# A two-layer perceiver block on one core: the first weights of four stages are loaded in the normalisation before them

## The diff under test

Three small classes own the first weights of a stage, with their semaphores: `ProjectionWeights` (both attentions), `DeltaInputs` (delta stage) and `QueryWeights` (latent stage). Each is made before the normalisation, whose SyncE program runs its `load`; the stage then uses its buffers and waits on its semaphores. The output weights, the biases, the context rows and the rotary tables are still loaded in the stage. In the delta stage, SyncE's wait between the small loads and the two first head weights is gone. Each class has a `Mem` scope with semaphores that is closed after its stage.

```diff
-def attention_stage(nc, g, tag, wq, wk, wv, wo, kvT, kv_dram, bias, masked_score, prefetch=None):
+class ProjectionWeights:
+    def __init__(self, m, wk, wv, wq, kvT=None, kv_dram=None):
+        ...
+        self.loaded = {n: m.sem(f"loaded_{n}") for n in ("kv", "wk", "wv", "wq")}
+    def load(self, sp):
+        if self.kv_dram is not None:
+            for b in range(BATCH):
+                sp.dma_start(self.kvT[:, 0, b * SEQ:(b + 1) * SEQ], self.kv_dram[b, :, 0:SEQ]).then_inc(self.loaded["kv"], 16)
+        for n, buf in (("wk", self.wk), ("wv", self.wv), ("wq", self.wq)):
+            sp.dma_start(buf[:, :, :], self.dram[n].rearrange("(c p) n -> p c n", p=P)).then_inc(self.loaded[n], 16)
+
+def attention_stage(nc, g, tag, weights, wo, kvT, kv_dram, bias, masked_score, prefetch=None):
...
         def _(sp):
-            if kv_dram is not None:
-                for b in range(BATCH):
-                    sp.dma_start(kvT[:, 0, b * SEQ:(b + 1) * SEQ], kv_dram[b, :, 0:SEQ]).then_inc(loads["kv"], 16)
-            sp.dma_start(wk_sb[:, :, :], wk.rearrange("(c p) n -> p c n", p=P)).then_inc(loads["wk"], 16)
-            sp.dma_start(wv_sb[:, :, :], wv.rearrange("(c p) n -> p c n", p=P)).then_inc(loads["wv"], 16)
-            sp.dma_start(wq_sb[:, :, :], wq.rearrange("(c p) n -> p c n", p=P)).then_inc(loads["wq"], 16)
             if bias:
...
+class DeltaInputs:
...
+    def load(self, sp):
+        H, dram = self.H, self.dram
+        sp.dma_start(self.wab[:, :, :], dram["L0_attn_W_ab"].rearrange("(c p) n -> p c n", p=P)).then_inc(self.loaded, 16)
...
+        for h in range(2):
+            sp.dma_start(self.w[h][:, :, :], self.heads(h)).then_inc(self.w_loaded[h], 16)
...
-            sp.dma_start(wab[:, :, :], dram["L0_attn_W_ab"].rearrange("(c p) n -> p c n", p=P)).then_inc(loaded, 16)
...
-            sp.wait_ge(loaded, 80)
-            for h in range(2):
-                sp.dma_start(w[h][:, :, :], w_heads(h)).then_inc(w_loaded[h], 16)
...
+class QueryWeights:
...
+    def load(self, sp):
+        self.load_wq(sp, 0)
+        self.load_wkc(sp, 0)
...
-                load_wq(0)
                 load_rows(0, loaded[0])
-                load_wkc(0)
                 load_rows(1, loaded[1])
...
-        norm_stage(nc, g, "n1", 1e-5)
         with ExitStack() as c2:
+            mk = Mem(nc, c2, "kv0")
+            kv = mk.sb("ctxT", [P, 1, TOK])
+            weights = ProjectionWeights(mk, dram["L0_xattn_Wkv"][:, 0:D], dram["L0_xattn_Wkv"][:, D:2 * D],
+                                        dram["L0_xattn_Wq"], kv, dram["ctxT"])
+            norm_stage(nc, g, "n1", 1e-5, prefetch=weights.load)
+            attention_stage(nc, g, "l0x", weights, dram["L0_xattn_Wout"], kv, dram["ctxT"], None, FMIN)
...
-        norm_stage(nc, g, "n2", 1e-5)
-        delta_stage(nc, g, dram)
+        with ExitStack() as c2:
+            delta_inputs = DeltaInputs(Mem(nc, c2, "dnw"), dram)
+            norm_stage(nc, g, "n2", 1e-5, prefetch=delta_inputs.load)
+            delta_stage(nc, g, dram, delta_inputs)
...
-        norm_stage(nc, g, "n4", 1e-5)
-        latent_attention_stage(nc, g, dram)
+        with ExitStack() as c2:
+            query_weights = QueryWeights(Mem(nc, c2, "laq"), dram)
+            norm_stage(nc, g, "n4", 1e-5, prefetch=query_weights.load)
+            latent_attention_stage(nc, g, dram, query_weights)
...
-            norm_stage(nc, g, "n5", 1e-5)
...
+                norm_stage(nc, g, "n5", 1e-5, prefetch=weights.load)
```

More of the change, by code:

```diff
@@ L167, in _ @@
                 nc.scalar.copy(g.xT[:, :, t * P:(t + 1) * P], tp[t % 2][:, :, :]).then_inc(copied, 1)
-def attention_stage(nc, g, tag, wq, wk, wv, wo, kvT, kv_dram, bias, masked_score, prefetch=None):
+class ProjectionWeights:
+    def __init__(self, m, wk, wv, wq, kvT=None, kv_dram=None):
+        self.dram = {"wk": wk, "wv": wv, "wq": wq}
+        kc = wk.shape[0] // P
+        self.wk, self.wv = m.sb("wk", [P, kc, D]), m.sb("wv", [P, kc, D])
+        self.wq = m.sb("wq", [P, DC, D])
+        self.kvT, self.kv_dram = kvT, kv_dram
+        self.loaded = {n: m.sem(f"loaded_{n}") for n in ("kv", "wk", "wv", "wq")}
[6 more added lines that the diff above has]
+def attention_stage(nc, g, tag, weights, wo, kvT, kv_dram, bias, masked_score, prefetch=None):
     H, HD = 16, 32
@@ L197, in attention_stage @@
         m = Mem(nc, ctx, tag)
-        wq_sb, wo_sb = m.sb("wq", [P, DC, D]), m.sb("wo", [P, DC, D])
-        wk_sb, wv_sb = m.sb("wk", [P, KC, D]), m.sb("wv", [P, KC, D])
+        wq_sb, wk_sb, wv_sb = weights.wq, weights.wk, weights.wv
+        wo_sb = m.sb("wo", [P, DC, D])
         qT, kT = m.sb("qT", [P, DC, TOK]), m.sb("kT", [P, DC, TOK])
@@ L216, in attention_stage @@
         TOTAL = [bank[6 + i][:, SEQ:2 * SEQ] for i in range(2)]
-        loads = {n: m.sem(f"loaded_{n}") for n in ["kv", "wq", "wk", "wv", "wo", "bias"]}
+        loads = {n: m.sem(f"loaded_{n}") for n in ["wo", "bias"]}
+        loads.update(weights.loaded)
         masks = m.sem("masks")
@@ L499, in _, with __init__, heads, delta_stage @@
                     V.tensor_tensor(g.x[:, t, :], g.x[:, t, :], bo[:, :], ALU.add).then_inc(y_added, 1)
-def delta_stage(nc, g, dram):
+class DeltaInputs:
+    H, NS, TAPS = 16, 40, 4
+    def __init__(self, m, dram):
+        H = self.H
+        self.dram = dram
+        self.w = [m.sb(f"w{i}", [P, DC, 4 * P]) for i in range(2)]
+        self.scal = m.sb("scal", [P, H, self.NS])
+        self.wab = m.sb("wab", [P, DC, 2 * H])
+        self.dtb, self.alog, self.normw = m.sb("dtb", [P, H]), m.sb("alog", [P, H]), m.sb("normw", [P, P])
+        self.loaded = m.sem("loaded")
+        self.w_loaded = [m.sem(f"w_loaded{i}") for i in range(2)]
+    def heads(self, h):
+        return self.dram["L0_attn_W_heads"][bass.ds(h * D, D), :].rearrange("(c p) n -> p c n", p=P)
+    def load(self, sp):
+        H, dram = self.H, self.dram
+        sp.dma_start(self.wab[:, :, :], dram["L0_attn_W_ab"].rearrange("(c p) n -> p c n", p=P)).then_inc(self.loaded, 16)
+        sp.dma_start(self.dtb[:, :], dram["L0_attn_dt_bias"].partition_broadcast(P)).then_inc(self.loaded, 16)
+        sp.dma_start(self.alog[:, :], dram["L0_attn_A_log"].partition_broadcast(P)).then_inc(self.loaded, 16)
+        sp.dma_start(self.normw[:, :], dram["L0_attn_norm_w"].partition_broadcast(P)).then_inc(self.loaded, 16)
+        sp.dma_start(self.scal[:, :, 0:3 * self.TAPS], dram["L0_attn_conv"].rearrange("p (h n) -> p h n", h=H))\
+          .then_inc(self.loaded, 16)
+        for h in range(2):
+            sp.dma_start(self.w[h][:, :, :], self.heads(h)).then_inc(self.w_loaded[h], 16)
+def delta_stage(nc, g, dram, inputs):
     H, DK, DV, TAPS = 16, 128, 128, 4
@@ L524, in delta_stage @@
         m = Mem(nc, ctx, "dn")
-        w = [m.sb(f"w{i}", [P, DC, 4 * P]) for i in range(2)]
+        w, scal, wab = inputs.w, inputs.scal, inputs.wab
+        dtb, alog, normw = inputs.dtb, inputs.alog, inputs.normw
         wo = m.sb("wo", [P, H // 2, D])
-        scal = m.sb("scal", [P, H, NS])
         hs = [m.sb(f"hs{i}", [P, 2, NS]) for i in range(2)]
-        wab = m.sb("wab", [P, DC, 2 * H])
-        dtb, alog, expa = m.sb("dtb", [P, H]), m.sb("alog", [P, H]), m.sb("expa", [P, H])
+        expa = m.sb("expa", [P, H])
         ab = m.sb("ab", [P, NT, 2 * H])
@@ L533, in delta_stage @@
         cum, last_cum = m.sb("cum", [P, NT, H]), m.sb("last_cum", [P, NT, H])
-        normw = m.sb("normw", [P, DV])
         low = m.sb("low", [P, P])
@@ L584, in bank_k @@
             return 1 - j
-        loaded, wo_loaded = m.sem("loaded"), m.sem("wo_loaded")
+        loaded, wo_loaded = inputs.loaded, m.sem("wo_loaded")
         own, pool_own = m.sem("own"), m.sem("pool_own")
-        w_loaded = [m.sem(f"w_loaded{i}") for i in range(2)]
+        w_loaded = inputs.w_loaded
         front_own, norm_own = m.sem("front_own"), m.sem("norm_own")
@@ L605, in delta_stage @@
         block = ctx.enter_context(nc.Block())
-        def w_heads(h):
-            return dram["L0_attn_W_heads"][bass.ds(h * D, D), :].rearrange("(c p) n -> p c n", p=P)
         def pipeline(eng, turn):
@@ L637, in _ @@
                     sp.wait_ge(S["z_ps"], 2 * pair + (j - 1))
-                    sp.dma_start(w[j][:, :, :], w_heads(2 * pair + j)).then_inc(w_loaded[j], 16)
+                    sp.dma_start(w[j][:, :, :], inputs.heads(2 * pair + j)).then_inc(w_loaded[j], 16)
             for j in range(2):
@@ L2018, in _, with __init__, load_wq, load_wkc @@
                 c.link(V.tensor_tensor(g.x[:, t, :], g.x[:, t, :], sq[:, t, :], ALU.add))
-def latent_attention_stage(nc, g, dram):
+class QueryWeights:
+    def __init__(self, m, dram):
+        self.dram = dram
+        self.r1, self.r2 = m.sb("r1", [P, 2, D]), m.sb("r2", [P, 2, 384])
+        self.r1_loaded, self.r2_loaded = m.sem("r1_loaded"), m.sem("r2_loaded")
+    def load_wq(self, sp, G):
+        h = 2 * (G % 8)
```

(44 more changed lines are left out.)

## The computation

```python
x = x + _L0_xattn_ref(_layernorm(x), ctx_512, ...)   # causal attention, 16 heads of 32
x = x + _L0_attn_ref(_layernorm(x), ...)             # delta rule: convolution, scan, 16 heads of 128
x = x + _L0_ffn_ref(_layernorm(x), ...)              # 64 experts, top 8 of each token
x = x + _L1_xattn_ref(_layernorm(x), ctx_512, ...)   # latent attention over 4096 keys, rotary
x = x + _L1_attn_ref(_layernorm(x), ...)             # attention with biases, 16 heads of 32
x = x + _L1_ffn_ref(_layernorm(x), ...)              # ternary weights
```

```python
qp = q @ Wq.T; kv = latent_kv @ Wkv_expand.T                      # first attention
mixed = h @ W_qkv; beta = sigmoid(h @ W_b); a = h @ W_a           # delta rule
q_big = einsum('bshk,hkq->bshq', hidden_q @ Wq.T, w_kc_q)         # latent attention
kqv = x @ Wqkv + bqkv                                             # second attention
```

## Where the time went without the edit

| What | Value |
|---|---|
| median of 3 executions | 2746.2 us |
| profiled execution, its own time | 2747.86 us |
| span of the profile | 2746.1 us |
| TensorE matmul busy | 2454.1 us (89%) |
| VectorE busy | 1777.4 us (65%) |
| ScalarE busy | 1220.7 us (44%) |
| GpSimd busy | 1111.3 us (40%) |
| mean granted TensorE clock | 0.931 |
| queue of the SyncE-issued loads, share of 16 engines' span | 17.9% |

### One profiled run, no edit

How to read it: one execution, slowest core, us unless ns; L and a number is a source line. 1 busy time by engine, 2 the same in 40 slices (tenths; PEclk the granted TensorE clock), 3 DMA queues, 4 the chain that set the end, 5 groups by cost and what they waited for, 6 DMA issues and landing times. The chain is left out here.

```text
span 2746.1 us, 33873 instructions
## 1 busy us (share of the span) xinstructions
PE 2454.1 (89%) x11932; PEld 1770.3 (64%) x11932; DVE 1777.4 (65%) x3142; ACT 1220.7 (44%) x1632; POOL 1111.3 (40%) x795
## 2 busy tenths in 40 slices
PE   6699999999878699996799999999999999987746
PEld 3467887878763455553477777777777777763414
DVE  3466666667521444442788888888888888841777
ACT  4322222222110122221277777777777777780622
POOL 0111101111100345452376767777666666790002
PEclk9899999999759799998899999999999999997968
DMA  1200000100000899995400000000000000005000
GB/s 58 66 32 31 32 16 32 31 32 29 18 0 8 270 282 294 286 298 137 159 19 28 24 28 27 27 28 27 28 28 28 27 28 28 14 10 191 1 8 16
DMA packets 87685, 186.93 MB, mean 68 GB/s; under 512 B 12963, under 2 KB 32547, under 8 KB 87024
## 3 DMA queue, kind: packets, MB, share of 16 engines
q1 hardware_dynamic: 72864, 158.47, 17.9%
q0 software_dynamic: 14672, 26.50, 4.9%
HBM read 171.82 MB, written 21.50 MB: 70 GB/s over the span
## 5 line engine op out<-in xcount | busy, mean ns | idle before, releaser
L2584 POOL TENSOR_TENSOR lh_acc<-lh_acc,lh_e 128x512 f32<-128x512 f32 x240 | 359.7, 1499 | 284.9 <-ACT lh_e L2471 275.4
L2678 DVE TENSOR_TENSOR lh_lo<-lh_e,lh_hi 128x1024 fp32r<-128x1024 f32 x256 | 445.2, 1739 | 40.5 <-ACT lh_e L2471 40.1
L2587 POOL TENSOR_TENSOR lh_acc<-lh_acc,lh_e 128x512 f32<-128x512 f32 x240 | 376.6, 1569 | 18.8
L2659 DVE TENSOR_REDUCE lh_nmx<-psum 128x1 f32<-128x512 f32 x512 | 334.3, 680 | 74.5 <-PE psum L2281 73.8
L2468 ACT ACTIVATE lh_hi<-psum 128x1024 fp32r<-128x1024 f32 x256 | 262.3, 1025 | 258.8 <-PE psum L2299 258.7
L2462 ACT COPY psum<-lh_mrow 128x1024 f32<-128x1024 f32 x256 | 262.1, 1024 | 5.9
L2471 ACT ACTIVATE lh_e<-psum 128x1024 f32<-128x1024 f32 x256 | 261.2, 1020 | 3.7 <-POOL lh_acc L2587 3.7
L2310 PE MATMUL psum<-lh_hi,la_kv_hl 128*128 128x512 f32 x512 | 243.7, 476 | 0.5 <-ACT lh_cxT L2477 0.5
L2311 PE MATMUL psum<-lh_hi,la_kv_hl 128*128 128x512 f32 x512 | 202.6, 396 | 0.0
L2297 PE MATMUL psum<-lh_qh,la_kvT_hi 128*128 128x512 f32 x512 | 202.6, 396 | 0.0
L2298 PE MATMUL psum<-lh_qh,la_kvT_lo 128*128 128x512 f32 x512 | 201.0, 393 | 0.0
(11 more groups left out here) (371 smaller groups left out, 4896.6 us busy)
## 6 DMA issues: line engine op xcount, KB each, us to landing
moew_gu<-in_L_ffn_gate_up SPq DMA_DIRECT2D x64, 768.0 KB, 8.8
moew_wd<-in_L_ffn_w_down SPq DMA_DIRECT2D x64, 384.0 KB, 21.9
dn_w<-in_L_attn_W_heads SPq DMA_DIRECT2D x16, 1024.0 KB, 5.2
lh_r<-in_L_xattn_Wq SPq DMA_DIRECT2D x16, 512.0 KB, 3.7
lh_r<-in_L_xattn_Wo SPq DMA_DIRECT2D x16, 512.0 KB, 3.7
lh_r<-in_L_xattn_w_kc_q SPq DMA_DIRECT2D x16, 384.0 KB, 3.1
in_raw_all<-in_ctx SPq DMA_DIRECT2D x16, 256.0 KB, 4.7
ffnw_up<-in_L_ffn_up SPq DMA_DIRECT2D x1, 4096.0 KB, 21.9
```

The lines of the kernel that those rows point to most:

```text
L2584: nc.gpsimd.tensor_tensor(a, a, e[n % 2][:, 0, :], ALU.add).then_inc(S["summing"], 1)
L2587: nc.gpsimd.tensor_tensor(a, a, e[n % 2][:, 1, :], ALU.add).then_inc(S["summed"], 1)
L2659: V.tensor_reduce(nmx[:, t, c:c + 1], src[:, :], AX.X, ALU.max, negate=True).then_inc(S["max_done"], 1)
L2678: V.tensor_tensor(lo[n % 2][:, :, :], e[n % 2][:, :, :], hi[n % 2][:, :, :].bitcast(F32), ALU.subtract).then_inc(S["lo_ready"], 1)
```

## Measured

New time over old: 0.9933, so faster.

The change made the kernel 0.7% faster: 2724.8 us against 2743.0 us, medians of 10 executions each, ratio 0.9933 with a 95% interval of 0.9922 to 0.9945. That is 18.2 us, and 15 to 21 us by the interval. Single executions spread over 10 us before and 14 us after, so the two profiled executions (spans 2746.1 and 2721.4 us) lie further apart than the medians.

What follows compares the result with a forecast made beforehand. The prediction took TensorE's idle waits for first weights at four borders, then a serial chain through TensorE, as the bound: 3.9 + 6.1 + 3.0 + 5.2 - 1.5 = 16.7 us saved; forecast 2728.5 us, between 2719 and 2736.

Steps and rivals of the forecast that it cites:

- The waits: TensorE's idle time behind the border at four stage starts, taken away: 3.9, 6.1, 3.7 and 5.2 us.
- the 11 us: Length of each normalisation ahead of the four stages, about 11 us, claimed long enough to hide the loads.
- 3.0 of 3.7 us: Latent stage: gain kept, since W_kr, queued behind the context rows, comes only some 3 us earlier.
- The clearing scopes: Four added scopes that clear semaphores, 0.4 us each, half of a 0.73 us border: 1.5 us lost.
- The bonus: At the borders, TensorE may reach its speed earlier behind a shorter idle time: 0 to 2.5 us each.
- Range and sign: Whole kernel: 2719 to 2736 us; chances 0.69 faster by over 0.5%, 0.28 within, 0.03 slower by over 0.5%.
- The rival: Latent stage granted a slightly lower clock after the earlier start, eating the 17 us and 6 more: 2752 us.

## Afterwards

### Why the prediction was right

**The main cause.** Four stages began with TensorE idle for 5.1 to 7.4 us because the loads that their first matmul needs were issued only when the stage's own block began. The change issues them one normalisation earlier, and the four idle times shrink to 1.4 to 1.5 us. With the loads put back into the stages and all else kept, the kernel took 2746.9 us, where the kernel before the change took 2742.4 beside it (ratio 1.0023, interval 1.0008 to 1.0038); with the change the ratio is 0.9933. So the gain comes from the issue time alone.

**The waits.** The prediction took each idle time less 1.34 us of border that stays, 3.9, 6.1, 3.7 and 5.2 us. The four idle times themselves fell by 3.7, 6.1, 3.7 and 5.2 us (5.21 to 1.53, 7.43 to 1.38, 5.08 to 1.38, 6.56 to 1.38), so this is right to 0.2 us. The normalisations that hide the loads are a little shorter than the 11 us that it gave them, about 10 us from SyncE's first load to the stage's first matmul (103.60 to 113.48 us in the delta stage), and were long enough. Seven kernels were profiled beside the one with filled idle time: before and after the change, with all loads put back, with the delta stage's loads moved alone, with all but these moved, with four empty scopes, and with the added scopes folded into the stages' own. TensorE's not-busy time per stage (with the normalisation ahead of it) parts into two groups, by where that stage's loads are issued.

| stage | loads in the stage, us | loads in the normalisation, us | difference of the means |
|---|---|---|---|
| first attention | 21.0, 21.5, 21.3, 22.0 | 17.3, 17.7, 17.2 | 4.1 |
| delta | 61.3, 62.3, 62.4, 61.2 | 55.6, 55.5, 55.4 | 6.3 |
| latent | 59.0, 57.4, 57.4, 60.3 | 56.0, 54.8, 59.8 | 1.6 |
| second attention | 31.9, 32.2, 31.9, 32.4 | 26.9, 26.9, 26.7 | 5.3 |

The differences have the cost of the added scopes in them wherever scopes were added. Three rows part cleanly. The latent row doesn't: its spread is larger than its gain.

**The latent stage keeps less than its wait.** The prediction kept 3.0 of 3.7 us, since W_kr comes behind the context rows. That was the right mechanism, but the term was 1 us too large. Counted from SyncE's first issue in the stage, the matmuls on W_kr start after 20.4 us (1304.72 - 1284.30), where it was 22.5 (1321.28 - 1298.76): 2.1 us earlier. Most of it is that SyncE comes 1.6 us sooner to the issue of W_kr, which stands behind the same row loads in its program. Counted from the end of TensorE's work in the normalisation, the matmuls on W_kr start after 23.7 to 23.9 us in the four kernels with the loads in the stage and after 21.6 to 22.3 us in the three with early loads, 1.9 us apart in the mean; less 0.35 us for the scope that is the 1.6 of the table. The first matmuls themselves got 2.6 us quicker (6.26 to 3.69) in the two kernels compared, but the wait for W_kr swallows that.

**The clearing scopes.** The prediction charged 1.5 us for four. The gaps ahead of the normalisations grew by 0.26, 0.26, 0.35 and 0.25 us, 1.1 together. Four empty scopes added to the kernel before gave a ratio of 0.9998 (0.9980 to 1.0016), so their cost is below what the runs can part from nothing; in its profile the same gaps grew by 1.4 us together. So 1.5 was a fair size for a term that was guessed as half of a border.

**The bonus that was left out of the sum.** The prediction allowed 0 to 2.5 us per border for TensorE reaching its speed earlier, and put none into the 16.7 us. It is real, and it was left too small in one stage, the delta stage. The first matmuls fell from 7.04 to 5.44 us in the delta stage, from 6.26 to 3.69 in the latent stage, and from 16.58 to 13.97 in the second attention. Filling the idle time with unused matmuls, with the loads left where they were, gave 3.65, 3.72 and 13.90 us, and a kernel 6.2 us faster. In the delta stage and the second attention all seven kernels bear out that the idle time ahead slows them: 7.03 to 7.04 us against 5.35 to 5.51, and 15.45 to 16.58 against 13.97. In the latent stage they don't part so: 5.64 to 6.68 us with the loads in the stage, but 3.69, 3.69 and once 5.64 with early loads, behind the same 1.38 us of idle time. The Trainium skill ("TensorE: Matmul & The Clock Gate", section "Loop structure matters more than you think") says that TensorE drops to its lower clock in a long wait for a DMA and runs the matmuls behind it slowly; the traces of the delta stage agree, the granted clock being 0.50 (1.2 GHz, the lower of its two levels) at 121 to 129 us of the kernel before, behind 7.43 us of idle time, and 0.88 in the same stretch of the filled one.

In the delta stage the gain goes on behind the start: its busy time for the same 4244 matmuls fell by 4.0 us in all, 722.85 to 718.83, only 1.6 of them in the first group. With the delta stage's loads moved alone it fell to 718.76, and with all loads moved but these it stayed at 722.34. Filled idle time doesn't bring this part: there the stage's own matmuls took 719.8 us (726.07 less 6.25 of unused ones), and behind the first group 716.2 us, as before (715.8), where the kernel after has 713.4. In the second attention it fell by 2.6 us between the two kernels compared, but over all seven the groups overlap (104.2 to 106.5 us with the loads in the stage, 101.6 to 105.9 with early ones). The first attention went the other way: in the profile after, its busy time is 2.1 us longer, its first 8 matmuls take 6.68 us and not 5.47, and its granted clock is 0.95 and not 0.97. But with all but the delta stage's loads moved its busy time was 75.9 us, and among the kernels with the loads in the stage it was 77.4 or 75.7 us, and the first 8 matmuls took up to 6.50 us there too. So this is no more than the spread between executions.

**Range and sign.** The terms summed to 16.7 us, and 18.2 were measured. The figure forecast, 2728.5 us, is 17.7 below the 2746.2 us of three executions before, 1.0 more than its sum, and the prediction doesn't say from where. Ten executions before gave 2743.0 us, so the kernel after came out at 2724.8 and not 2728.5 for the greater part because the starting figure was 3.2 us too high, and only by 0.5 us through the gain. The rival, a lower clock in the latent stage that would eat the gain, cost nothing: the granted clock there is 0.98 before and 0.97 after, but TensorE's busy time 1144.38 us before and 1144.27 after. Means of idle and busy time over these profiles would give more than 18.2 us, 17.3 us of idle and, over the four stages, 6.5 us of busy time; this busy time was left out of the sum. The medians of whole executions, with a spread of 10 us and more, leave the difference open, and with it how much of the closeness of 16.7 and 18.2 is luck.

**What stays open.** With loads put back but buffers and scopes kept, the kernel is 2 to 10 us above before, and the borders explain 1.1. No stretch of its profile is longer by more than 2 us, but that execution, 2743.4 us, was the shortest of its seven. Whether the place of the buffers matters wasn't tried alone; the kernel with four empty scopes, which leaves the buffers where they were, had an interval that overlaps this one. And the delta stage's loads moved alone made the kernel 15 us faster by the ratio (10 to 19), all the others without these 13 us (7 to 18); that sums to more than the 18 us (15 to 21) of both at once, while in the profiles the stretches do add up.

### What to carry to other kernels

Where stages follow one another behind a meeting of all engines, look at the first matmul of each: if a DMA releases it and nothing in its input depends on the stage before, its load can be issued a stage earlier, for the idle time less the cost of the border. That sum came out to a few tenths of a microsecond in three of four stages; in the fourth a later load held the work back, and 1.9 of 3.7 us were kept. The next wait on the same queue decides how much a stage keeps. Time differences of single executions can mislead when they spread over 10 us; TensorE's length minus busy time per stage was steady to 1.2 us in three of four stages, and it told waits from clock.

### What the runs showed of the hardware

An idle TensorE costs twice. Behind 6.56 us of idle time the second attention's 32 matmuls took 16.58 us, behind 1.38 us 13.97, and behind unused matmuls 13.90. Unused work in the idle gaps of four stages made the kernel 6.2 us faster by the medians (ratio 0.9965 to 0.9995).

With early loads the delta stage starts 6 us sooner, and its clock differs far behind the start too. Here is the kernel before in the delta stage, 24 to 48, 48 to 100, 100 to 360 and 360 to 760 us behind the start of the normalisation, in the windows view (span; length; busy time and instructions of TensorE matmul, weight load, VectorE, ScalarE and GpSimd; granted clock; DMA share; GB/s):

```profile
129.23:153.23 24.00, 19.74 (x79) 11.99 (x79) 15.04 (x33) 8.54 (x15) 1.04 (x1) 0.84 0.24 83
153.23:205.23 52.00, 49.49 (x243) 33.06 (x243) 34.58 (x62) 10.48 (x18) 8.11 (x6) 0.90 0.11 37
205.23:465.23 260.00, 255.47 (x1687) 209.29 (x1687) 164.17 (x332) 65.76 (x100) 31.77 (x24) 0.95 0.09 29
465.23:865.23 400.00, 366.87 (x2147) 293.34 (x2146) 203.61 (x417) 82.16 (x121) 34.41 (x25) 0.87 0.06 19
```

And the same for the kernel after:

```profile
127.65:151.65 24.00, 22.39 (x91) 13.07 (x89) 15.04 (x28) 5.01 (x9) 4.78 (x4) 0.90 0.14 44
151.65:203.65 52.00, 49.45 (x294) 37.06 (x294) 37.20 (x71) 13.32 (x23) 4.05 (x3) 0.97 0.08 23
203.65:463.65 260.00, 255.46 (x1696) 209.82 (x1694) 167.30 (x334) 65.36 (x98) 31.77 (x24) 0.96 0.09 29
463.65:863.65 400.00, 367.19 (x2090) 290.24 (x2089) 196.40 (x404) 79.52 (x118) 34.41 (x25) 0.86 0.06 19
```

The granted clock is 0.90, 0.97 and 0.96 where it was 0.84, 0.90 and 0.95; in the last stretch it is 0.86 where it was 0.87. As the work stands some 6 us earlier in the kernel after, the same stretch holds other matmuls, so the busy time of the whole stage tells more. It is 722.9, 722.3, 722.3 and 726.0 us in four kernels with the delta stage's loads in the stage, and 718.8, 718.8 and 715.6 us in three with them early. The clock goes with it: in the traces' clock records TensorE stands at the lower level for 171, 171, 171 and 183 us of the stage in the first four, and for 160, 160 and 150 us in the other three. That an earlier issue shortens it is shown by these kernels; why it does so this far on wasn't tried. The idle gap alone isn't the reason, since unused matmuls in it left the busy time behind the first group at 716.2 us, where it was 715.8.

A granted clock of 1.00 can mean that there is no record. From 16.5 to 21 us the windows view gives 1.00 for the kernel after, while the first attention's first 8 matmuls take 6.68 us and the next 8 of that shape 3.60. But the first clock record of that trace begins at 23.0 us, with full clock, and the view counts what lies ahead of it as 1.00. The matmuls show the level there: they take 1061 ns each until then (the first of them 1193, the one that runs into it 995) and 593 ns behind it, and in the kernel before the same step stands where its first record begins, at 24.3 us.
